# The first norm applied by ScalarE instead of GpSimd, with a new order of calls, in a Mamba and feed-forward block

### What is the reference?

```python
def mamba(x):                                   # x = ln(input)
    xz = layernorm(x, norm_w, norm_b) @ W_in    # 128 -> 2 * 256
    x_ssm, z = split(xz, 2)
    u = silu(causal_conv4(x_ssm) + conv_b)
    dt, B, C = split(u @ W_x, [64, 80])
    delta = softplus(dt @ W_dt + b_dt)
    # for each of 256 channels and 16 states:
    # h_t = exp(delta * A) * h_(t-1) + delta * B * u
    y = sum_over_states(h * C) + u * D
    return x + (y * silu(z)) @ W_out

def ffn(x):                                     # x = ln(x2)
    h = silu((x @ w1.T) * s1) * ((x @ w2.T) * s2)   # 128 -> 512
    h = gelu((h @ h1.T) * hs1)
    h = gelu((h @ h2.T) * hs2)
    return (h @ w3.T) * s3                      # 512 -> 128

x2 = x + ln(mamba(ln(x)))
out = x2 + ln(ffn(ln(x2)))
```

### What was edited?

ScalarE applies both norms as scale and bias. GpSimd makes the two biases, `shift_x` and `shift_pre`, in two more small operations of its chain of roots, and waits for `xh` to have been used before it overwrites them. The lists of calls of all engines are put in a new order; no call besides these is added or dropped. Of the lists, `step` is shown, with the first loads, and the end of VectorE's `tail`. A line of "..." marks what is left out.

```diff
-ROOT_STEPS = {"pre": 8, "o1": 4, "x2": 3, "fin": 4}
+ROOT_STEPS = {"pre": 10, "o1": 4, "x2": 3, "fin": 4}
...
+        shift_pre, shift_x = sb("shift_pre", [P, 2, TT]), sb("shift_x", [P, TT])
...
# SyncE, head: the first loads of the broadcast rows, by groups of units
+                load_wide(s, 0, [0])
                 load_wide(s, 0, [2])
-                load_wide(s, 0, range(0, 2))
+                load_wide(s, 0, [1])
+                load_wide(s, 0, [4])
                 load_wide(s, 0, [3])
+                weights_row(s, 0)
+                load_wide(s, 0, [7])
+                load_wide(s, 0, [6])
                 load_wide(s, 0, [5])
-                load_wide(s, 0, [7])
-                load_wide(s, 0, [4])
-                load_wide(s, 0, [6])
...
# ScalarE
+            def outer_norm(s, ahead):
+                if s.has(ahead):
+                    b = s.i + ahead
+                    act.wait_ge(xres_loaded, (b + 1) * 16)
+                    act.wait_ge(rstd_done["pre"], (b + 1) * ROOT_STEPS["pre"])
+                    wait(act, o1_ready, b)
+                    for t in range(TT):
+                        nc.scalar.activation(xl[:, t, :], x_res[:, t, :], ACT.Identity, scale=rstd_pre[:, s.slot(ahead), t:t + 1],
+                                             bias=shift_pre[:, s.slot(ahead), t:t + 1]).then_inc(xl_ready, 1)
+
+            def both_norms(s, ahead):
+                if s.has(ahead):
+                    b = s.i + ahead
+                    act.wait_ge(rstd_done["pre"], (b + 1) * ROOT_STEPS["pre"])
+                    act.wait_ge(x_loaded, (b + 1) * 16)
+                    for t in range(TT):
+                        nc.scalar.activation(xh[:, t, :], xh[:, t, :], ACT.Identity, scale=r2[:, t:t + 1],
+                                             bias=shift_x[:, t:t + 1]).then_inc(xh_ready, 1)
...
             def step(s):
                 second_gelus(s, -2, [3])
-                exp_table()
-                decays(s, 0, [3])
+                both_norms(s, 1)
+                exp_table()
                 softplus_logs(s, 0, 1)
                 gated_rows(s, -1, 1)
                 normed_rows(s, 1)
-                decays(s, 0, range(4, 9))
+                decays(s, 0, range(3, 8))
+                finish(s, -2)
                 x_conv_silu(s, 1, 0)
-                finish(s, -2)
+                o1_normed(s, -1)
                 x_conv_silu(s, 1, 1)
-                o1_normed(s, -1)
                 z_silus(s, 1, range(0, 2))
                 exp_table()
-                decays(s, 0, range(9, 11))
+                decays(s, 0, [8])
                 copy_x_dbl(s, 1)
-                decays(s, 0, [11])
+                decays(s, 0, [9])
                 softplus_parts(s, 1, 0)
-                copy_du(s, 0, 1)
                 upper_rows(s, -1)
                 softplus_logs(s, 1, 0)
-                gates(s, -1, range(0, 4))
-                exp_table()
-                decays(s, 0, range(12, 16))
+                gates(s, -1, [0])
+                copy_du(s, 0, 1)
+                gates(s, -1, range(1, 3))
+                outer_norm(s, 0)
+                gates(s, -1, [3])
+                exp_table()
+                decays(s, 0, range(10, 14))
                 first_gelus(s, -1, range(0, 2))
                 exp_table()
+                decays(s, 0, range(14, 16))
                 decays(s, 1, range(0, 2))
                 first_gelus(s, -1, range(2, 4))
                 exp_table()
                 decays(s, 1, [2])
-                second_gelus(s, -1, [0])
+                second_gelus(s, -1, range(0, 2))
                 copy_du(s, 1, 0)
+                second_gelus(s, -1, [2])
+                gated_rows(s, 0, 0)
                 softplus_parts(s, 1, 1)
-                second_gelus(s, -1, [1])
-                gated_rows(s, 0, 0)
-                second_gelus(s, -1, [2])
...
# GpSimd, pre_root: two more steps (both_norms and outer_norm are gone here)
+                wait(pool, xh_ready, b * TT)
...
+                pool.wait_ge(done, b * per + 8)
+                nc.gpsimd.tensor_tensor(shift_x[:, :], nmean[:, slot, :], r2[:, :], ALU.mult).then_inc(done, 1)
+                nc.gpsimd.tensor_tensor(shift_pre[:, slot, :], nmean[:, slot, :], rstd_pre[:, slot, :], ALU.mult).then_inc(done, 1)
...
             def step(s):
-                products(s, -1, range(13, 16))
-                both_norms(s, 1)
+                products(s, -1, range(12, 16))
                 products(s, 0, range(0, 2))
                 add_logs(s, 0, 1)
-                products(s, 0, range(2, 4))
                 root(s, -2, "fin", yn_ready)
+                products(s, 0, [2])
                 root(s, -1, "o1", o1n_ready)
                 add_x2(s, -2)
                 add_x(s, -1)
-                products(s, 0, [4])
+                delta_u(s, 0, 1)
                 root(s, -1, "x2", xf_ready)
-                delta_u(s, 0, 1)
                 x2_normed(s, -1)
-                products(s, 0, range(5, 9))
+                products(s, 0, range(3, 6))
                 add_logs(s, 1, 0)
+                products(s, 0, [6])
                 delta_u(s, 1, 0)
-                outer_norm(s, 0)
+                products(s, 0, [7])
                 pre_root(s, 2)
-                products(s, 0, [9])
-                lower_first_gelus(s, -1, [0])
-                products(s, 0, [10])
-                lower_first_gelus(s, -1, [1])
-                products(s, 0, [11])
+                products(s, 0, range(8, 10))
+                lower_first_gelus(s, -1, range(0, 2))
+                products(s, 0, range(10, 12))
                 lower_first_gelus(s, -1, range(2, 4))
-                products(s, 0, [12])
...
# VectorE
             def step(s):
+                units(s, 0, [1])
                 gate(s, -1, 1)
                 units(s, 0, [2])
                 deltas(s, 0, 1)
-                units(s, 0, [3])
+                result_stats(s, -2)
                 add_residual(s, -1)
-                result_stats(s, -2)
                 o1_stats(s, -1)
-                units(s, 0, range(4, 6))
+                units(s, 0, range(3, 5))
                 x2_stats(s, -1)
-                units(s, 0, range(6, 8))
+                units(s, 0, range(5, 7))
                 lower_rows(s, -1)
-                units(s, 0, [8])
+                units(s, 0, [7])
                 gated_products(s, -1, [0])
+                deltas(s, 1, 0)
+                gated_products(s, -1, [1])
                 pre_stats(s, 2)
-                gated_products(s, -1, [1])
-                deltas(s, 1, 0)
-                gated_products(s, -1, [2])
+                gated_products(s, -1, range(2, 4))
+                units(s, 0, range(8, 11))
                 gate(s, 0, 0)
-                gated_products(s, -1, [3])
-                units(s, 0, range(9, 16))
-                units(s, 1, range(0, 2))
+                units(s, 0, range(11, 16))
+                units(s, 1, [0])
...
# VectorE, end of tail
                 gate(s, -1, 1)
+                result_stats(s, -2)
                 add_residual(s, -1)
-                result_stats(s, -2)
                 o1_stats(s, -1)
...
# TensorE
                 def step(s):
-                    project_out(s, -1)
-                    w_in(s, 1, 0)
                     w_in(s, 1, 1)
-                    last_parts(s, -3, [2])
                     units(s, 0, [1])
-                    third_parts(s, -2, [1])
                     w_gate(s, 1, range(0, 2))
-                    third_parts(s, -2, [2])
+                    units(s, 0, [2])
                     project_x(s, 1)
-                    units(s, 0, range(2, 4))
                     w_delta(s, 1, 0)
+                    turn_rows(s, -1)
+                    units(s, 0, [3])
+                    first_layers(s, -1, [0])
                     units(s, 0, [4])
-                    turn_rows(s, -1)
-                    last_parts(s, -3, [3])
+                    first_layers(s, -1, [1])
                     units(s, 0, [5])
-                    third_parts(s, -2, [3])
-                    first_layers(s, -1, [0])
+                    last_parts(s, -3, [1])
+                    first_layers(s, -1, range(2, 4))
                     units(s, 0, [6])
-                    first_layers(s, -1, [1])
-                    last_parts(s, -2, [0])
-                    first_layers(s, -1, [2])
+                    second_layer(s, -1, range(0, 2))
                     units(s, 0, [7])
-                    second_parts(s, -1, [0])
-                    first_layers(s, -1, [3])
+                    second_layer(s, -1, [2])
                     add_skip(s, 0, 1)
                     units(s, 0, [8])
-                    second_layer(s, -1, range(0, 2))
-                    units(s, 0, [9])
-                    second_layer(s, -1, range(2, 4))
-                    units(s, 0, range(10, 12))
+                    second_layer(s, -1, [3])
+                    last_parts(s, -3, [2])
```

(150 more changed lines are left out.)

578 lines of the change are left out of this document (275 added, 303 removed).

### Where does the old version spend its time?

How to read it: one execution, slowest core, us unless ns; L and a number is a source line. 1 busy time by engine, 2 the same in 40 slices (tenths; PEclk the granted TensorE clock), 3 DMA queues, 4 the chain that set the end, 5 groups by cost and what they waited for, 6 DMA issues and landing times. The chain is left out here.

```text
span 1228.8 us, 18010 instructions
## 1 busy us (share of the span) xinstructions
PE 1048.5 (85%) x5180; PEld 723.5 (59%) x5180; DVE 1088.4 (89%) x1740; ACT 945.5 (77%) x1420; POOL 1014.6 (83%) x920
## 2 busy tenths in 40 slices
PE   7557798988979898997989799898979899795947
PEld 4345575665747566574756566575746657574634
DVE  1899999999999999999999999999999999898720
ACT  4764788888878789887888888787888988784423
POOL 3687888988889898888989888898889888787622
PEclk9667999999999999999999999999999999996979
DMA  6807061441608053250806244170705326080000
GB/s 206 282 16 278 11 246 49 164 140 56 236 11 288 15 193 109 91 201 12 291 11 229 75 135 168 36 256 12 279 24 182 121 71 212 11 283 18 1 9 10
DMA packets 64516, 154.73 MB, mean 126 GB/s; under 512 B 4912, under 2 KB 30320, under 8 KB 64112
## 3 DMA queue, kind: packets, MB, share of 16 engines
q1 hardware_dynamic: 64416, 153.56, 37.0%
HBM read 148.30 MB, written 6.82 MB: 126 GB/s over the span
## 5 line engine op out<-in xcount | busy, mean ns | idle before, releaser
L845 POOL TENSOR_TENSOR state<-state,bc_wide 128x1024 f32<-128x1024 f32 x256 | 601.3, 2369 | 19.5 <-DVE state L1194 19.5
L1194 DVE TENSOR_TENSOR_SCAN state<-decay,b_in 128x512 f32<-128x512 f32 x512 | 594.2, 1202 | 0.0
L408 ACT ACTIVATE decay<-delta,a_neg 128x512 f32<-128x512 f32 x512 | 326.0, 711 | 16.5 <-DVE state L1194 8.9
L1189 DVE TENSOR_TENSOR b_in<-du_rows,bc_wide 128x512 f32<-128x512 f32 x512 | 327.3, 685 | 3.9 <-DMA bc_wide<-bc_rows 3.9
L1473 PE MATMUL y<-ident,state 128*128 128x128 f32 x2048 | 280.4, 285 | 53.4 <-POOL state L845 52.2
L1473 PEld LDWEIGHTS y<-ident,state 128*128 128x128 f32 x2048 | 244.7, 147 | 126.5 <-POOL state L845 79.1
L1491 PE MATMUL work<-hid_a,h 128*128 128x512 f32 x480 | 211.0, 592 | 0.0
L1491 PEld LDWEIGHTS work<-hid_a,h 128*128 128x128 f32 x480 | 88.9, 190 | 100.4 <-issue 100.4
L1561 PE MATMUL work<-xn_t,w_conv 128*128 128x512 f32 x256 | 114.8, 601 | 0.9 <-ACT xn_t L427 0.9
L970 POOL TENSOR_TENSOR hid_b_lo<-whole,hid_b_hi 128x512 fp32r<-128x512 f32 x64 | 81.2, 1274 | 41.1 <-ACT hid_b_hi L546 28.8
L528 ACT ACTIVATE whole<-work,s 128x512 f32<-128x512 f32 x64 | 44.0, 688 | 88.2 <-PE work L1507 87.7
(11 more groups left out here) (125 smaller groups left out, 1534.0 us busy)
## 6 DMA issues: line engine op xcount, KB each, us to landing
bc_wide<-bc_rows SPq DMA_DIRECT2D x128, 1024.0 KB, 9.4
xh<-in_x SPq DMA_DIRECT2D x16, 256.0 KB, 5.9
x_res<-in_x SPq DMA_DIRECT2D x16, 256.0 KB, 2.7
out<-out_t SPq DMA_DIRECT2D x16, 256.0 KB, 5.7
h<-in_h SPq DMA_DIRECT2D x1, 1024.0 KB, 7.0
h_r<-h_raw SPq DMA_DIRECT2D x1, 1024.0 KB, 7.9
bc_rows<-dbl SPq DMA_DIRECT2D x16, 64.0 KB, 1.6
decay<-in_conv_w SPq DMA_DIRECT2D x1, 512.0 KB, 3.4
```

The lines of the kernel that those rows point to most:

```text
L408: nc.scalar.activation(decay[:, unit_of(b, u) % A_SLOTS, k, :], delta[:, c, :], ACT.Exp, scale=a_neg[:, c, n:n + 1]).then_inc(decay_ready, 1)
L845: nc.gpsimd.tensor_tensor(state[:, slot, :, :], state[:, slot, :, :], bc_wide[:, g, 1, :, :], ALU.mult).then_inc(prod_ready, 1)
L1189: nc.vector.tensor_tensor(b_ps[:, k, :], du_ps[:, :], bc_wide[:, g, 0, k, :], ALU.mult).then_inc(input_ready, 1)
L1194: nc.vector.tensor_tensor_scan(state[:, slot, k, :], decay[:, whole_unit % A_SLOTS, k, :], b_ps[:, k, :], 0.0, ALU.mult, ALU.add).then_inc ...
```

### How long did it take before?

| what | value |
|---|---|
| median of 3 runs | 1229.87 us (1229.86 to 1230.91) |
| the profiled execution's own time | 1230.76 us |
| its span | 1228.8 us |
| VectorE busy | 1088.4 us, 89% |
| TensorE busy | 1048.5 us, 85% |
| GpSimd busy | 1014.6 us, 83% |
| ScalarE busy | 945.5 us, 77% |
| from 400 to 600 us: VectorE, TensorE, GpSimd, ScalarE busy | 191.40, 179.35, 179.47, 167.83 us |

### Did it help?

Slower: a run takes 0.93% more time than it did.

The change made the kernel slower: 1241.42 us against 1229.86 us, a ratio of 1.0093 with an interval of 1.0081 to 1.0105. The profiled execution's span is 1240.8 us, where it was 1228.8 us.

A forecast was written before the change was run, and what follows sets the result against it. The prediction took VectorE to bound the kernel. With about zero change per sequence, 1229.9 us less 2 us at the start and 1.2 us at the end gave about 1226.5 us, between 1209 and 1246 us.

The forecast's parts named there:

- VectorE bounds the loop: Steady loop: VectorE's own work stays, so only its waits, some 3 us per sequence, the start and the end can change.
- GpSimd's relief: GpSimd in the loop: gives up eight operations of 0.45 us, 3.6 us per sequence, worth about nothing in time.
- ScalarE's eight operations: ScalarE in the loop: takes over GpSimd's eight operations at about 0.51 us each, 4.1 us per sequence.
- 0.6 us of it: Ahead of VectorE's predicated copy: one norm application replaces a decay pair before the softplus logs, 0.6 us more wait.
- a filler: Feed-forward gated products: losing the gate between third and fourth adds 0.7 us of wait; 0.3 us gained ahead of the first.
- The 0.3 us gained at the lower rows: VectorE's wait ahead of the lower rows: a shorter path to them gives 0.3 us per sequence.
- the rest comes to about zero per sequence: Loop total: products leaving GpSimd sooner should give back most of the remaining added waits, about zero per sequence.
- The strongest rival: Some 14 sequences: added 0.6 and 0.4 us waits stay, 14 us less 3 us, 1241 us; slower overall had chance 0.32.
- The start: Before the loop: VectorE's 3.9 us wait for the first wide rows shrinks as group 0 loads first, 2 us saved.
- The end: After the loop: the result's statistics move into 6.2 us of idle time ahead of the residual's addition, 1.2 us saved.

### Why was the prediction wrong?

The forecast was 1226.5 us, faster by 0.3%, with a range of 1209 to 1246 us; the kernel took 1241.4 us, slower by 0.9%. The range held it, the direction was wrong.

The main cause: in the new order ScalarE, which works through its list in order, comes too late to the norm of o1 (the Mamba output), and in each sequence VectorE now waits 1.36 us for x2, the input plus that normed output. The new order takes a unit of scans, 3.42 us, out of VectorE's work ahead of the statistics of x2, but ScalarE, with five pairs of decays, the final norm, a table load and a SiLU ahead of the o1 norm, comes to it only 2.0 us earlier. From the second chunk's gate of the first sequence to that of the 15th this wait grew from 1.2 to 17.3 us, and the stretch by 17.0 us, from 70.4 to 71.6 us per sequence.

With one of GpSimd's products moved behind its root for o1 and four units' decays made over a quarter of their columns, which frees 2.56 us on ScalarE ahead of the norm, the wait falls from 13.2 to 3.2 us in ten sequences, a sequence takes 70.6 us, and the kernel 1227.1 us against 1230.3 us of the kernel before. The product moved behind alone left the wait at 13.2 us and the kernel at 1240.2 us. The wait is where ScalarE's lateness shows, and not the whole of it: with the product behind the root and the o1 norm moved ahead of the SiLU the wait fell to 3.5 us, other waits came, and the kernel still took 1241.9 us. That the pulled-forward unit is what made ScalarE's list too long is read from the two timelines and not shown by a run; putting the unit back removed the wait but brought larger ones elsewhere (1324.8 us), and leaves this part open.

Point by point:

- That VectorE bounds the loop and only its waits can change: right as an account of VectorE's time, as its work per sequence stayed and its waits grew. What the waits come to was set by ScalarE's list. (Ten sequences take 704 us by the gates, not 698; nothing hangs on it.) The Trainium skill, "Perfetto Trace Analysis", Optimization Strategy, says the same of method: find the gaps of the most-contended engine and what each waits for. The trace agrees, VectorE being the busiest at 89% before.
- That GpSimd's relief is worth nothing by itself: right. With the norms on GpSimd and the rest of the new order the kernel took 1245.0 us against 1232.1 us; the order alone costs as much as the whole change, 71.8 us per sequence against 71.6.
- That ScalarE's eight operations cost 4.1 us per sequence: over-sized. Four in a row took 1.64 us, so 3.3 us. That 0.6 us of it would show ahead of the predicated copy, the last step of the softplus: not here. The wait there is 0.53 us per sequence, as before (0.50). ScalarE begins the softplus logs 0.82 us after the gate of the second chunk, where it was 2.25 us: the decay pair that stood ahead of them now stands behind, and the norm fills time in which ScalarE would wait for TensorE (0.97 us with the norms on GpSimd). In the old order the mechanism is real: with the norms alone moved to ScalarE the kernel took 1248.0 us against 1232.1 us, and VectorE waited some 1.2 us more per sequence for the softplus.
- That the gated products of the feed-forward part lose a filler, 0.4 us net per sequence: right in sign, over-sized. Their wait went from 2.0 to about 2.2 us. The 0.3 us gained at the lower rows (the remainder of the feed-forward part's input) is right.
- That the rest comes to about zero per sequence, because products come out of GpSimd sooner: this is the step that failed. Instead of zero it came to 1.2 us per sequence, 17.0 us in fourteen, and by far the most of it at a wait that the sum put at nothing. The sum was made over waits that the old trace showed. The wait for x2 was 0.1 us per sequence there, as VectorE's work covered the chain to within that, and the prediction never laid the chain through GpSimd and ScalarE beside the work that is left ahead of it.
- The strongest rival that it named, 14 us of waits that nothing gives back and 1241 us, has the right time by the wrong waits, which is luck: it put 0.6 us at the predicated copy and 0.4 us at the gated products, where 0.03 and about 0.2 us came.
- The start gave 0.9 us, not 2: VectorE's wait for the broadcast rows fell from 3.9 to 2.2 us, but its first softplus came 0.75 us later. The end gave 4.2 us, not 1.2: 2.2 us between the second chunk's gates of the last two sequences, which were not forecast, and 1.9 us behind the last gate. Of these, 1.0 us had come by the statistics of o1, as the result's statistics moved into the idle time as forecast, and 0.9 us at the wait for x2.

### What carries over to other kernels?

When an order of calls is changed, lay each chain that leaves the bound engine and returns to it beside the work which that engine keeps between the two points; a wait of zero before says only that the two were equal or that there was room, and not how much. An engine that is busy 80% of the time, with an in-order list, can hold the loop: here work taken off it where it would wait for others anyway gave nothing (the norms in the new order), 2.56 us taken off ahead of a return point gave 0.9 us per sequence, and 2.5 us of decays moved behind one return point landed ahead of the next and made the kernel 1271.5 us long.

### What did the runs show of the hardware?

ScalarE's table load took 1.28 us, and the SiLU behind it began 1.29 us after the load had begun, so there was no further gap. The norm ahead of the load had ended 0.02 us before it. The Trainium skill, "ScalarE: Activation LUTs", What ACT_TABLE_LOAD costs, gives 1283 ns for the load, which this trace shows too (mean 1283 ns), and about 1380 ns of drain beside it, about 2.66 us in all. Here the norm ended at 620.70 us, the load began at 620.72 and the SiLU at 622.01, so by the measurement, which decides, a switch cost 1.3 us of this chain.

A norm piece of 128 x 128 took 482 ns on ScalarE in the changed kernel and 454 ns on GpSimd in the kernel before, but four in a row took 1.64 us on ScalarE and 1.75 us on GpSimd: ScalarE's overlap, and their mean times four, 1.93 us, overstates their cost.
